# Start of a two-layer attention kernel: key projections ahead of queries, first queries by half columns, batch two's projections two row tiles later, one score-to-value turn a step at the end

### What is the reference?

```python
def attn1(x):                      # x: [2, 1024, 128], 16 heads of 8
    q, k, v = heads(x @ Wq.T + bq), heads(x @ Wk.T + bk), heads(x @ Wv.T + bv)
    w = softmax(einsum("bshd,bzhd->bhsz", q, k) / sqrt(8))
    return merge(einsum("bhsz,bzhd->bshd", w, v)) @ Wo.T + bo

def attn2(x):
    q, k, v = heads(x @ Wq.T + bq), heads(x @ Wk.T + bk), heads(x @ Wv.T + bv)
    q = (q / norm(q) + query_embedding) * softplus(temperature)
    h = merge(softmax(q @ k.T / sqrt(8)) @ v)
    routed = softmax(h @ Wr.T + br) kept at its top 3 of 15, times 3
    sw = softmax(h @ Ws.T + bs)
    gate = 2 * sw[0] * sum(sw) + 2 * sw[1] * sum(routed)
    return (h * gate) @ Wp.T + bp

x = x + attn1(layernorm(x))
out = x + attn2(layernorm(x))
```

### What was edited?

The key projections of batch one are formed and split ahead of the queries, into other PSUM banks. SP issues all loads of pair 0's keys; the two that ACT's queue issued before are gone from it. POOL loads pair 0's queries in two halves of 512 columns, six DMAs for each half instead of six in all, and PE waits for the second half only at row tile 4. Batch two's eight pieces follow row tiles 2 to 7 of pair 0 and row tiles 0 and 1 of pair 1, where before they followed row tiles 0 to 7 of pair 0; the two matmuls that kept PE busy between pair 1's row tiles are removed. ACT forms batch two's second parts before it copies the values out, not after. In the last ten steps both groups of value matmuls follow the third score matmul, where before one followed the second and one the fourth.

```diff
--- before.py
+++ after.py
@@ -251,22 +251,23 @@
 
 
         first_bank = {("t", 0, 0): ST[:, 0, :], ("t", 0, 1): ST[:, 1, :],
-                      ("q", 0, 0): MX[:, 0, 0:HALF], ("k", 0, 0): MX[:, 1, 0:HALF],
-                      ("q", 0, 1): MX[:, 0, HALF:], ("k", 0, 1): MX[:, 1, HALF:],
+                      ("k", 0, 0): MX[:, 0, 0:HALF], ("k", 0, 1): MX[:, 1, 0:HALF],
+                      ("q", 0, 0): MX[:, 0, HALF:], ("q", 0, 1): ST[:, 0, :],
                       ("v", 0, 0): ST[:, 2, :], ("v", 0, 1): PV[:, :],
                       ("t", 1, 0): ST[:, 0, :], ("t", 1, 1): ST[:, 1, :],
                       ("q", 1, 0): PV[:, :], ("q", 1, 1): ST[:, 2, :],
                       ("k", 1, 0): ST[:, 0, :], ("k", 1, 1): ST[:, 1, :],
-                      ("v", 1, 0): PV[:, :], ("v", 1, 1): ST[:, 0, :]}
+                      ("v", 1, 0): PV[:, :], ("v", 1, 1): ST[:, 2, :]}
         FIRST = list(first_bank)
 
-        BETWEEN = {qt: FIRST[8 + qt:9 + qt] for qt in range(TILES)}
+        BETWEEN = {(0, qt): FIRST[6 + qt:7 + qt] for qt in range(2, TILES)}
+        BETWEEN[1, 0], BETWEEN[1, 1] = FIRST[14:15], FIRST[15:]
 
         x_loaded = [sem(f"x_loaded{b}") for b in range(B)]
         w_loaded = sem("w_loaded")
         ones_ready = sem("ones_ready")
         fill_ready = sem("fill_ready")
-        ld_queries = sem("ld_queries")
+        ld_queries = [sem(f"ld_queries{half}") for half in range(2)]
         ld_first, ld_first_shift = sem("ld_first"), sem("ld_first_shift")
         scaled = sem("scaled")
         small_act = sem("small_act")
@@ -350,16 +351,17 @@
                 eng.dma_start(STQ[r:r + 1, p % BUFS, :], NB[TILES * hh:TILES * (hh + 1), p % 2, part, :])\
                    .then_inc(ld_first_shift if (p, hh) == (0, 1) else ld_m[hh][p % 2], 16)
 
-        def load_first(eng, kind, part):
-
+        def load_first(eng, kind, part, half=None):
+
+            cols = slice(0, S) if half is None else slice(half * HALF, (half + 1) * HALF)
             for c in range(3):
                 for hh in range(2):
                     if MAIN_PARTS[kind][c] == part:
                         rows = slice(HEAD_ROWS * hh + DH * c, HEAD_ROWS * hh + DH * (c + 1))
                         head = slice(DH * hh, DH * (hh + 1))
-                        to, source = ((STQ[rows, 0, :], QB[head, part, :]) if kind == "q" else
-                                      (STK[rows, 0, :], KB[head, 2 - part, :]))
-                        eng.dma_start(to, source).then_inc(ld_queries if kind == "q" else ld_first, 16)
+                        to, source = ((STQ[rows, 0, cols], QB[head, part, cols]) if kind == "q" else
+                                      (STK[rows, 0, cols], KB[head, 2 - part, cols]))
+                        eng.dma_start(to, source).then_inc(ld_first if half is None else ld_queries[half], 16)
 
         def store_main(eng, g, q=True):
 
@@ -430,8 +432,9 @@
             sp.wait_ge(fill_ready, 2)
             sp.wait_ge(k_first, 2)
             load_first(sp, "k", 0)
+            sp.wait_ge(k_second, 2)
+            load_first(sp, "k", 1)
             sp.wait_ge(q_second, 2)
-            sp.wait_ge(k_second, 2)
             store_main(sp, 0)
             store_main(sp, 0, q=False)
             sp.wait_ge(q_third, 1)
@@ -474,18 +477,18 @@
 
         @block.tensor
         def _(pe):
-            def maxima_ready(pm):
+            def maxima_ready(pm, qt):
 
                 if pm == 0:
-                    pe.wait_ge(ld_queries, 6 * 16)
+                    pe.wait_ge(ld_queries[qt // 4], 6 * 16)
                     pe.wait_ge(ld_first, 6 * 16)
                 else:
                     pe.wait_ge(ld_st[pm % BUFS], 64 * (pm // BUFS + 1))
 
             def maxima(pm, qt, hh, kh):
 
-                if qt == 0 and hh == 0 and kh == 0:
-                    maxima_ready(pm)
+                if qt in (0, 4) and hh == 0 and kh == 0:
+                    maxima_ready(pm, qt)
                 use = MX_USE["row", pm, qt, hh]
                 if kh == 0:
                     wait(pe, mx_taken, use - 1)
@@ -495,10 +498,6 @@
                                         STK[rows, pm % BUFS, here], start=True, stop=True)
                 if kh == 1:
                     done.then_inc(mx_ready, 1)
-
-            def keep_clock(to):
-
-                nc.tensor.matmul(to, w["k1"], W[:, W_COLS["k1"][0]:W_COLS["k1"][0] + HALF], start=True, stop=True)
 
             def turn_maxima(pm):
 
@@ -573,7 +572,11 @@
                         scores(p, s, j)
                         if p + ahead < ALL_PAIRS:
                             maxima(p + ahead, qt, j // 2, j % 2)
-                        if at % 2 == 1:
+                        if (p, s) >= FREE_STEP:
+                            if at == 2:
+                                values_before(p, s, 0)
+                                values_before(p, s, 1)
+                        elif at % 2 == 1:
                             values_before(p, s, at // 2)
                     for kind, g, n in extra_at(p, s):
                         extra(kind, g, n)
@@ -636,24 +639,25 @@
             pe.wait_ge(scaled, 2)
             for kind, g, n in FIRST[:8]:
                 tile(kind, g, n, first_bank[kind, g, n]).then_inc(first_full, 1)
-            for qt in range(TILES):
+            def first_rows(pm, qt):
+
                 for hh, kh in ((0, 0), (0, 1), (1, 0), (1, 1)):
-                    maxima(0, qt, hh, kh)
-                for kind, g, n in BETWEEN.get(qt, []):
+                    maxima(pm, qt, hh, kh)
+                for kind, g, n in BETWEEN.get((pm, qt), []):
                     if kind == "q":
                         pe.wait_ge(v_ready, 2)
                     elif kind == "v":
-                        pe.wait_ge((q_first, k_first)[n], 3)
+                        pe.wait_ge(q_first, 3 + n)
                     tile(kind, g, n, first_bank[kind, g, n]).then_inc(first_full, 1)
+
+            for qt in range(TILES):
+                first_rows(0, qt)
             pe.wait_ge(q_first, 4)
             turn_maxima(0)
-            pe.wait_ge(v_full, 2)
             pe.wait_ge(k_first, 4)
             for qt in range(AHEAD):
-                for hh, kh in ((0, 0), (0, 1), (1, 0), (1, 1)):
-                    maxima(1, qt, hh, kh)
-                if qt + 1 < AHEAD:
-                    keep_clock(PV[:, :])
+                first_rows(1, qt)
+            pe.wait_ge(v_full, 2)
             for p in range(ALL_PAIRS):
                 pair(p)
             pe.wait_ge(mx_taken, len(MX_USE))
@@ -757,14 +761,13 @@
             for full, (kind, g, n) in enumerate(FIRST[:6]):
                 act.wait_ge(first_full, full + 1)
                 act_extra(kind, g, n, src=first_bank[kind, g, n])
-                if (kind, n) == ("k", 0):
+                if (kind, n) == ("k", 1):
+                    act_extra("k second", 0, 0)
+                elif (kind, n) == ("q", 0):
+                    act_extra("k second", 0, 1)
                     act_extra("q second", 0, 0)
-            for name, n in (("k second", 0), ("q second", 1), ("k second", 1)):
-                act_extra(name, 0, n)
-
-            act.wait_ge(fill_ready, 2)
-            act.wait_ge(k_second, 2)
-            load_first(act, "k", 1)
+            act_extra("q second", 0, 1)
+
             act.wait_ge(small_ready, 2)
             nc.scalar.activation(soft[:, 1:2], soft[:, 0:1], ACT.Exp, scale=-1.0).then_inc(small_act, 1)
             act.wait_ge(small_act, 1)
@@ -775,6 +778,10 @@
             for full, (kind, g, n) in enumerate(FIRST):
                 if g == 0:
                     continue
+                if (kind, n) == ("v", 0):
+                    for name in ("q second", "k second"):
+                        for half in range(2):
+                            act_extra(name, 1, half)
                 act.wait_ge(first_full, full + 1)
                 src = first_bank[kind, g, n]
                 here = slice(n * HALF, (n + 1) * HALF)
@@ -789,9 +796,6 @@
                     act.wait_ge(first_rest, REST)
                 if kind != "v":
                     act_extra(kind, g, n, src=src)
-            for name in ("q second", "k second"):
-                for n in range(2):
-                    act_extra(name, 1, n)
 
             for p in range(ALL_PAIRS):
                 pair(p)
@@ -996,7 +1000,6 @@
                 maximum(0, qt)
             split_first()
 
-            dve.wait_ge(v_full, 1)
             for qt in range(AHEAD):
                 maximum(1, qt)
             dve.wait_ge(small_act, 2)
@@ -1213,10 +1216,11 @@
                              1.0).then_inc(ones_ready, 1)
             norm(1, 1)
             pool.wait_ge(fill_ready, 2)
-            pool.wait_ge(q_first, 2)
-            load_first(pool, "q", 0)
-            pool.wait_ge(q_second, 2)
-            load_first(pool, "q", 1)
+            for half in range(2):
+                pool.wait_ge(q_first, half + 1)
+                load_first(pool, "q", 0, half)
```

(2 more changed lines are left out.)

### What did one profiled run look like?

The page is one execution under the profiler, slowest core; times in us unless marked ns, Lnnn a source line. Parts: engine busy times, 40 slices in busy tenths (PEclk is TensorE's granted clock), DMA queues, the critical chain, the costliest instruction groups (busy, mean ns, idle before and its releaser), DMA issues.

```text
span 687.6 us, 15948 instructions
## 1 busy us (share of the span) xinstructions
PE 648.0 (94%) x6428; PEld 187.0 (27%) x6428; DVE 647.2 (94%) x738; ACT 595.2 (87%) x1122; POOL 220.8 (32%) x268
## 2 busy tenths in 40 slices
PE   4689999999999999999999999999999999999993
PEld 2222222222222332322222333322222222222332
DVE  7699999999999988999999998999999999999586
ACT  4548999999999778799999888799999999999880
POOL 6475001111113169882112258894001311111100
PEclk9699999999999999999999999999999999999997
DMA  3605001001013001033002100033102101000020
GB/s 116 208 28 202 24 26 38 25 25 38 25 33 92 4 24 38 25 112 112 29 21 70 54 27 28 10 117 116 37 25 68 60 25 39 24 26 8 9 91 31
DMA packets 19666, 36.28 MB, mean 53 GB/s; under 512 B 6236, under 2 KB 6268, under 8 KB 19592
## 3 DMA queue, kind: packets, MB, share of 16 engines
q1 hardware_dynamic: 13432, 21.55, 9.9%
q0 software_dynamic: 6128, 13.67, 6.0%
q10 hardware_dynamic: 32, 0.03, 0.0%
HBM read 18.66 MB, written 16.11 MB: 51 GB/s over the span
## 4 chain that ended last, share of the span: by engine, by line
PE 78%; DVE 12%; ACT 5%; issue 2%; DMA 1%; POOL 1%; ACTq 0%; DVEq 0%; POOLq 0%
PE PV L546 36%; PE ST L531 32%; DVE NM L809 9%; ACT PT L688 4%; PE MX L494 3%; PE MX L607 1%; ACT E L702 1%; PE ST L593 1%; PE ST L512 1%; PE ST L599 1%; PE MX L630 1%; DVE stats L896 1%; PE MX L620 1%; DVE Z L1043 1%; DMA X<-x 1%
## 5 line engine op out<-in xcount | busy, mean ns | idle before, releaser
L809 DVE TENSOR_REDUCE NM<-MX 128x1 f32<-128x1024 f32 x512 | 584.6, 1212 | 15.7 <-PE MX L494 15.1
L688 ACT ACTIVATE PT<-ST 128x512 f32<-128x512 f32 x1024 | 554.9, 596 | 45.4 <-PE ST L531 30.8
L546 PE MATMUL PV<-PT,VA 128*32 128x256 f32 x4096 | 327.8, 392 | 6.1 <-ACT E L702 5.5
L494 PE MATMUL MX<-STK,STQ 62*128 62x512 bf16 x1024 | 310.3, 386 | 10.2 <-DMA STK<-KB 5.1
L531 PE MATMUL ST<-STQ,STK 64*128 64x512 bf16 x1024 | 309.3, 382 | 0.0
L546 PEld LDWEIGHTS PV<-PT,VA 128*32 128x32 f32 x4096 | 81.3, 108 | 213.7 <-issue 112.2
L531 PEld LDWEIGHTS ST<-STQ,STK 64*128 64x128 bf16 x1024 | 63.3, 93 | 201.5 <-ACT PT L688 173.1
L1063 POOL TENSOR_SCALAR NB<-TM 16x128 bf16<-16x128 f32 x31 | 9.0, 290 | 313.9 <-ACT TM L709 310.4
L494 PEld LDWEIGHTS MX<-STK,STQ 62*128 62x128 bf16 x1024 | 59.9, 94 | 26.5 <-DVE NM L809 18.5
L1135 POOL TENSOR_TENSOR RN<-N,half_neg 128x32 f32<-128x32 f32 x8 | 43.6, 5449 | 0.2
L350 POOL DMA_DIRECT2D STQ<-NB x62 | 34.4, 556 | 9.1 <-POOL NB L1065 9.1
(11 more groups left out here) (134 smaller groups left out, 272.8 us busy)
## 6 DMA issues: line engine op xcount, KB each, us to landing
STQ<-q_parts SPq DMA_DIRECT2D x62, 96.0 KB
STK<-k_parts SPq DMA_DIRECT2D x62, 96.0 KB
q_parts<-QB POOLq DMA_DIRECT2D x9, 256.0 KB, 2.9
q_parts<-QB POOLq DMA_DIRECT2D x3, 768.0 KB, 4.7
k_parts<-KB POOLq DMA_DIRECT2D x9, 256.0 KB, 2.9
k_parts<-KB POOLq DMA_DIRECT2D x3, 768.0 KB, 6.3
head_sums<-E SPq DMA_DIRECT2D x124, 18.0 KB
ON<-head_sums POOLq DMA_DIRECT2D x6, 256.0 KB, 3.6
```

Of the source, the lines that this page charges most:

```text
L494: done = nc.tensor.matmul(MX[:, use % 2, here], STQ[rows, pm % BUFS, qt * 128:(qt + 1) * 128], STK[rows, pm % BUFS, here], start=True, sto ...
L546: last = nc.tensor.matmul(PV[32 * g:32 * g + 32, cols], VA[:, p // PAIRS % 2, v:v + 32], PT[:, s % 2, j, cols], start=(s == 0 and part == ...
L688: nc.scalar.activation(PT[:, s % 2, j, :], st_bank(use), ACT.Exp).then_inc(st_taken, 1)
L809: nc.vector.tensor_reduce(NM[:, pm % 2, c:c + 1], MX[:, use % 2, :], AX.X, ALU.max, negate=True)\
```

### How long did it take before?

| what | before |
|---|---|
| median of 3 runs | 689.51 us (688.51 to 690.47) |
| the profiled execution | 689.49 us, span 687.6 us |
| PE busy | 648.0 us (94%) |
| DVE busy | 647.2 us (94%) |
| ACT busy | 595.2 us (87%) |
| POOL busy | 220.8 us (32%) |
| row maxima (DVE, line 809), 512 reductions | 584.6 us, 1212 ns each |
| exponentials (ACT, line 688), 1,024 of 128x512 | 554.9 us, 596 ns each |

### What was predicted before the run?

The prediction took DVE and PE, each 94% busy, to pace the middle and ACT to fill the last ten steps. Its terms, -0.9 - 0.6 + 0 = -1.5 us from 689.51, gave 688.0 us, range 686.0 to 690.2.

### What happened to the run time?

Change in run time: +0.73%.

| | median of 6 runs | range |
|---|---|---|
| before | 689.53 us | 688.51 to 691.59 |
| after | 694.22 us | 693.95 to 696.25 |

The ratio is 1.0073, 95% interval 1.0052 to 1.0094: the change makes the kernel about 5 us slower. The profiled execution of after took 695.89 us, with a span of 694.1 us, so it is one of the longer of its runs. First the head of its page: span, then busy time and share of each engine.

The account below looks back on a forecast made before the run.

Parts of the forecast that it names:

- The value pieces in pair 1 take the place of the two filler matmuls, at no cost.: Between pair 1's row tiles: batch two's value pieces replace the two filler matmuls on PE, counted at no cost.
- The pieces and PE's half clock: Pair 0's first two row tiles, 25 to 35 us: without pieces DVE runs unbroken; 0.6 us of 1.74 us idle gained.
- the 1.14 us that it held back for this: Part of DVE's 1.74 us idle, 25 to 35 us, left uncounted beyond 0.6 because PE's clock may recover later.
- The start of the maxima: Pair 0's start: keys first and earlier POOL loads bring first maxima from 23.44 to near 22.5 us, 0.9 us gained.
- The last ten steps: Last ten steps: ACT already full at 2.13 us each, fourth score comes about when ACT wants it; zero, within 0.5 us.
- DVE and PE pace the middle, so the start arrives at the end whole: Kernel's middle: DVE and PE each 94% busy, instructions unchanged, so a gain at the start reaches the end almost whole.

### Why was the prediction wrong?

The forecast was 688.0 us, 1.5 us faster, and it gave slower by over 0.3% a chance of 0.09. The kernel took 694.22 us, ratio 1.0073 (1.0052 to 1.0094).

**Main cause.** Batch two's projections two row tiles later delay all that hangs on the last of them, its values, and two chains from there meet at the start of pair 1, where PE needs pair 1's row maxima as rows (the shift rows, which POOL splits and a DMA loads). Alone, this part of the change took 694.39 us, 4.1 us more than before (ratio 1.0060, 1.0045 to 1.0075). Chain one: POOL's values come at 50.99 us instead of 42.73, so its add over X, which before ran from 46.65 to 51.29 us, runs from 54.38 to 59.02 and meets DVE's head scale. That instruction on one column then takes 1.23 us (1.86 with this part of the change alone) instead of 0.43, PE gets no free maxima buffer for 1.73 us instead of 0.85, and its granted clock, which fell before as well, stays low for longer at pair 0's start (0.73 from 55 to 60 us and 0.79 from 60 to 70, against 0.68 and 1.00). Chain two: POOL's stores are issued from 63.13 us instead of 55.39 and fill the DMA engines just when pair 1's shift rows are to be loaded. In the changed kernel the second chain is nearly hidden behind the first: PE waited 0.3 us for the shift rows there, and 2.6 us once the head scale was out of the way. So each chain is long enough alone: with the head scale moved ahead the kernel took 696.20 us, with the shift load put in front of the stores 694.64 us, and with both 691.00 us. What then remains over before, 0.2% (0.01 to 0.39), is of the size of what the last steps cost alone. That the two edits undo just this damage is not shown, as they were not tried on the kernel before, where the head scale also waited a little.

**"The value pieces in pair 1 take the place of the two filler matmuls, at no cost."** This is the step that failed most. On PE it holds at full clock: a value piece took 1.16 us with the pieces alone, near a filler's 1.12. In the profile of the full change the first one ran at half clock and took 2.08 us, and DVE waited 0.93 us for it. Above all, the filler had no reader, and the values have a long line of them: ACT's copies, POOL's additions, splits and stores. The prediction followed the moved work only on the engine that does it. POOL was 32% busy, and that hid that it is the engine that feeds pair 1.

The Trainium skill, "SBUF — State Buffer", section "SBUF: two separate sides", says that VectorE and GpSimd share a pair of SBUF ports under an exclusive lock, which a VectorE instruction with two SBUF inputs needs against a GpSimd instruction that reads SBUF, and that whoever comes second waits for the whole of the other. The trace agrees: the head scale, which reads two columns in SBUF, ended at 56.75 us, when POOL's add of 54.38 us had run its 2.32 us, and took 0.15 us where POOL was idle.

**The pieces and PE's half clock, counted as 0.6 us gained.** The first half of the argument was right: DVE made its first six reductions without a break, 7.06 us. But the clock stayed at half until 40 us, and the first query piece fell there with 2.07 us, for which DVE waited 1.68 us. From DVE's first reduction to its eleventh it was 14.30 us (24.86 to 39.16) against 13.45 before (24.48 to 37.93): 0.85 us lost, not 0.6 gained. That PE's lighter load might bring the clock back later was named in the prediction, but the 1.14 us that it held back for this were too little. A filler matmul in each of the two light row tiles did not mend this (694.73 us), so how much of it a better place for the pieces would save stays open.

**The start of the maxima, counted as 0.9 us gained.** The mechanism was right: the keys no longer end the wait, the queries do. The size is not shown. With keys first and half columns alone the maxima began at 22.75 us instead of 23.44, and the kernel took 688.46 us, ratio 0.9989 (0.9973 to 1.0005), so no gain beyond the noise. In the profile of the full change they began at 23.80 us, and over one profile of each kernel that was run they began at 22.73 to 24.12 us with the new opening and at 23.14 to 24.67 with the old. The first projections ran slower in the profile of the full change, but so did those of a kernel whose opening was left alone (5.59 us for eight, against 4.43), so that need not be an effect of the change.

**The last ten steps, counted as 0, give or take 0.5 us.** This term was mis-sized: alone they cost 1.0 us (690.83 us, ratio 1.0015, 1.0005 to 1.0026). The prediction read rightly that ACT was full, with 2.13 us a step, and that the fourth score would stand behind sixteen value matmuls. That it comes just when ACT wants it was the failed reading, as the path was not added up: third score 0.39, values 1.00, two scores 0.37, exponential 0.59, issue 0.05, in all 2.40 us. The third score cannot start early to hide anything: in six such steps PE waited 2.5 us in all for exponentials before it. PE saved its turn and ACT paid for it.

**DVE and PE pace the middle, so the start arrives at the end whole.** This was right, in the unwanted direction: pair 1's turn, in which PE lays its maxima out as rows, came at 70.77 us in the profile of the full change and at 65.64 with both chains cleared, 5.1 us apart, and the spans were 694.1 and 688.4 us, 5.7 apart.

### What carries over to other kernels?

When work is moved later in a program, follow its results through every reader, also on engines with much idle time, to the next point where all must meet, and note what other engines will be doing at the new time. Where two chains meet, removing one shows nothing: a run with each removed and one with both is needed before either is called innocent. In a step where one engine is just full, write out the new order as a chain with the durations of the rows; here such a sum gives 2.40 us a step instead of 2.13, where the prediction had left the term at zero.

### What did the runs show of the hardware?

- A DVE instruction on one column with two SBUF inputs took 0.15 us with POOL idle, and 0.27, 0.43, 1.23 and 1.86 us when POOL was in the midst of an instruction over 1,024 columns, as long as that still ran; the one that follows it, with one SBUF tensor input, took 0.15 us each time.
- A load of 2 KB took 1.6 us from issue to landing on POOL's queue when the DMA engines were free and 5.0 us behind 3.15 MB of stores. The load that SP issued took 6.10 us, though the stores were POOL's. The Trainium skill, "DMA: Bandwidth & Descriptors", section "Issuing engines are not separate DMA queues", says that the DMAs of all issuing engines run on the same 16 DMA engines; the 6.10 us agree with that.
- In the changed kernel PE had no matmul from 19.7 to 23.8 us, and its granted clock fell to 0.50 near 23 us. It stayed there until 40 us, with PE recorded busy for 3.47 of 5 us from 25 to 30 us and for 4.98 of 5 from 30 to 35.
